# Rebuilding the first aggregation of a two-layer graph and expert kernel

### Which function is being tuned?

```python
x = x + _L0_gnn_ref(_layernorm(x), adj, L0_gnn_w)
x = x + _L0_ffn_ref(_layernorm(x)[None], ...)[0]     # 16 experts, top 2
x = x + _L1_gnn_ref(_layernorm(x), adj, adj, ...)
x = x + _L1_ffn_ref(_layernorm(x)[None], ...)[0]     # 16 experts, top 2

def _L0_gnn_ref(x, adj, w):
    A = adj + jnp.eye(adj.shape[0], dtype=adj.dtype)
    deg = jnp.sum(A, axis=1)
    d_isqrt = jax.lax.rsqrt(deg)
    A_hat = A * d_isqrt[:, None] * d_isqrt[None, :]
    h = jnp.matmul(A_hat, x)
    return jax.nn.elu(jnp.matmul(h, w))
```

### What does the change do?

`x` is loaded in four parts between the adjacency tiles. GpSimd now normalises the tokens of a group and then, for each pair of row tiles, applies the degree's factor, all in place in `xagg`; VectorE's scaling is gone. VectorE copies three of eight turned banks instead of four of eight, ScalarE five. Products are opened per pair of row tiles (those of a group's first pair with half its columns), each turn of a tile carries two products' worth of columns from the waiting list, sorted by group, and the rest follow the last turn. The b1 turn moves behind four of these. The steps of the groups already aggregated are put at new places between the products; group 2's logits and gates come ahead of group 3's residual. ScalarE runs one small copy first, and the loops over row tiles are unrolled.

```diff
...
             return adj_flat[:, first:first + LATE_PIECE]
+        def dve_turns(t):
+            return t + (t + 1) // 2
+        def on_dve(t, q):
+            return q == 0 or (q == 1 and t % 2 == 0)
+        def evacuated(engine, t, q):
+            if on_dve(t, q):
+                engine.wait_ge(adjT_dve, dve_turns(t) + q + 1)
+            else:
+                first = 4 * t - dve_turns(t)
+                engine.wait_ge(adjT_act, first + q - (1 if t % 2 else 2) + 1)
         def window(table, kind, s, lo, hi, largest):
...
             more = []
-            for r in range(RING):
-                sp.dma_start(nat[:, r, :], adj[r * P:(r + 1) * P, :]).then_inc(nat_in[r], 16)
-                if r == 0:
-                    sp.dma_start(xres[:], x.rearrange("(t p) d -> p t d", p=P)).then_inc(x_in, 16)
+            def load_tile(t):
+                sp.dma_start(nat[:, t % RING, :], adj[t * P:(t + 1) * P, :]).then_inc(nat_in[t % RING], 16)
+            def load_x(g):
+                sp.dma_start(xres[:, g * GT:(g + 1) * GT, :],
+                             x[g * GW:(g + 1) * GW, :].rearrange("(t p) d -> p t d", p=P)).then_inc(x_in[g], 16)
+            load_tile(0)
+            load_tile(1)
+            load_x(0)
+            load_tile(2)
+            load_tile(3)
+            load_x(1)
             for dst, src in [
...
                 sp.dma_start(dst, src).then_inc(small_in, 16)
-            with sp.Fori(1, NT // RING) as i:
-                for r in range(RING):
...
+            for t in range(RING, NT):
+                sp.wait_ge(adj_turned, (t - RING + 1) * GT)
+                sp.wait_ge(deg_ready, t - RING + 1)
+                sp.wait_ge(nnz_ready, t - RING + 1)
+                load_tile(t)
+                if t in (RING, RING + 1):
+                    load_x(t - RING + 2)
             sp.wait_ge(adj_turned, NT * GT)
...
                 G.tensor_scalar(v, v, -1.0, None, ALU.mult).then_inc(signal, 1)
-            for g in range(NG):
-                r, d, m = (a[:, g * GT:(g + 1) * GT] for a in (rstd, dis, shift))
+            def normalised_tokens(g):
+                r, v = rstd[:, g * GT:(g + 1) * GT], shift[:, g * GT:(g + 1) * GT]
                 pool.wait_ge(input_stats_ready, g + 1)
-                steps.inc(G.tensor_scalar(m, mv[:, g * GT:(g + 1) * GT, 1], EPS, None, ALU.add))
-                steps.wait()
...
+                steps.inc(G.tensor_scalar(v, mv[:, g * GT:(g + 1) * GT, 1], EPS, None, ALU.add))
+                steps.wait()
+                steps.inc(G.tensor_tensor(r, v, neg_half[:], ALU.pow))
+                steps.wait()
+                for t in range(g * GT, (g + 1) * GT):
+                    steps.inc(G.tensor_scalar(xagg[:, t, :], xres[:, t, :], mv[:, t, 0:1], rstd[:, t:t + 1],
+                                              ALU.subtract, ALU.mult))
+            def scaled_pair(p):
+                d = dis[:, 2 * p:2 * p + 2]
+                pool.wait_ge(deg_ready, 2 * p + 2)
+                steps.inc(G.tensor_scalar(d, deg[:, 2 * p:2 * p + 2], 1.0, None, ALU.add))
+                steps.wait()
+                steps.inc(G.tensor_tensor(d, d, neg_half[:, 0:2], ALU.pow))
+                steps.wait()
+                for t in (2 * p, 2 * p + 1):
+                    last = G.tensor_scalar(xagg[:, t, :], xagg[:, t, :], dis[:, t:t + 1], None, ALU.mult)
+                last.then_inc(xs_ready, 1)
+            for p in range(NT // 2):
+                if p % 2 == 0:
+                    normalised_tokens(p // 2)
+                scaled_pair(p)
             send_tokens(0)
...
             more = []
-            with act.Fori(0, NT // RING) as i:
-                for r in range(RING):
...
+            act.wait_ge(consts, 1)
+            nc.scalar.copy(wide[0:1, 0, 0:1], neg_half[0:1, 0:1]).then_inc(table_warm, 1)
+            act.wait_ge(table_warm, 1)
+            for t in range(NT):
+                act.wait_ge(nat_in[t % RING], (t // RING + 1) * 16)
+                nc.scalar.activation(junkA, nat[:, t % RING, :], ACT.Copy,
+                                     accum_out=deg[:, t:t + 1]).then_inc(deg_ready, 1)
+                for q in range(GT):
+                    if not on_dve(t, q):
+                        act.wait_ge(adj_turned, t * GT + q + 1)
+                        nc.scalar.copy(adjT[:, q * GT:(q + 1) * GT, t * P:(t + 1) * P],
                                        bank[4 + q][:, :].rearrange("p (a b) -> p a b", a=GT)).then_inc(adjT_act, 1)
-                    act.wait_ge(deg_ready, i * RING + r + 1)
+                act.wait_ge(deg_ready, t + 1)
             def aggregated_out(l, g):
...
             def after_aggregation(l):
-                for s in range(NG + 2):
+                for s in range(NG + 1):
+                    if l == 0 and s == NG - 1:
+                        tokens_out(l, s - 1)
+                        xnT_out(l, s - 1)
                     if s < NG:
...
                         elu_halves(l, s)
-                    if 1 <= s <= NG:
+                    if s >= 1 and not (l == 0 and s == NG - 1):
                         tokens_out(l, s - 1)
...
                     dve.wait_ge(signal, t0 // GT + 1)
-            def scaled_tokens(g):
-                dve.wait_ge(xs_scale, g + 1)
...
+            def count_row(t):
+                V.tensor_scalar(junkV, nat[:, t % RING, :], 0.0, 0.0, ALU.is_gt, ALU.add,
+                                accum_out=nnz[:, t:t + 1]).then_inc(nnz_ready, 1)
+            def turned_out(t):
+                for q in range(GT):
+                    if on_dve(t, q):
                         dve.wait_ge(adj_turned, t * GT + q + 1)
...
                                       bank[4 + q][:, :].rearrange("p (a b) -> p a b", a=GT)).then_inc(adjT_dve, 1)
-                    dve.wait_ge(nnz_ready, t + 1)
-                    if g >= 1 and r == 0:
...
+            for t in range(NT):
+                dve.wait_ge(nat_in[t % RING], (t // RING + 1) * 16)
+                if t < NT - 1:
+                    count_row(t)
+                    turned_out(t)
+                else:
+                    turned_out(t)
+                    count_row(t)
+                dve.wait_ge(nnz_ready, t + 1)
+                if t % GT == 1:
+                    dve.wait_ge(x_in[t // GT], 16)
+                    layer_stats(xres, t // GT * GT, input_stats_ready)
             run(V.tensor_scalar(over[:], nnz[:], float(TOP), None, ALU.is_gt))
...
                 for s in range(NG + 1):
+                    if l == 0 and s == NG - 1:
+                        gate_group(l, s - 1)
                     if s < NG:
...
                     if s >= 1:
-                        gate_group(l, s - 1)
+                        if not (l == 0 and s == NG - 1):
+                            gate_group(l, s - 1)
                         rank_group(l, s - 1)
...
                                              start=(j == first), stop=(j == last)) for j in tiles]
-            def adj_rows(g, beside):
-                for r in range(RING):
-                    t = g * RING + r
-                    pe.wait_ge(nat_in[r], (g + 1) * 16)
+            def turn_tile(t, beside):
+                pe.wait_ge(nat_in[t % RING], (t // RING + 1) * 16)
+                for q in range(GT):
+                    if t >= 1:
+                        evacuated(pe, t - 1, q)
+                    for b in range(GT):
+                        last = T.transpose(bank[4 + q][:, b * P:(b + 1) * P],
+                                           nat[:, t % RING, (q * GT + b) * P:(q * GT + b + 1) * P], ident[:])
+                    last.then_inc(adj_turned, 1)
+                    for item in beside[q * len(beside) // GT:(q + 1) * len(beside) // GT]:
+                        aggregate(*item)
+            seen = [0]
+            def pair_in(p):
+                while seen[0] <= p:
                     for q in range(GT):
-                        if t >= 1:
-                            pe.wait_ge(adjT_dve if q < 2 else adjT_act, 2 * (t - 1) + q % 2 + 1)
...
+                        evacuated(pe, 2 * seen[0] + 1, q)
+                    pe.wait_ge(xs_ready, seen[0] + 1)
+                    seen[0] += 1
+            def aggregate(p, j, lo, hi, signal=False):
+                pair_in(p)
+                g = lo // GT
+                if j == LAST_TILE:
+                    for b in range(lo % GT, (hi - 1) % GT + 1):
+                        T.matmul(bank[g][:, b * P:(b + 1) * P], xagg[:, g * GT + b, :], ident[:],
+                                 start=False, stop=False)
+                product = T.matmul(bank[g][:, (lo - g * GT) * P:(hi - g * GT) * P], xagg[:, j, :],
+                                   adjT[:, j, lo * P:hi * P], start=(j == 0 and lo % GT == 0), stop=(j == LAST_TILE))
+                if signal:
+                    product.then_inc(agg_done[0], 1)
+            LAST_TILE = NT - 1
+            def opened_by(p):
+                items = []
+                for g in range(NG):
```

(122 more changed lines are left out.)

### What does the profiler show before the change?

One profiled execution on the slowest core, in us unless ns is written; L12 is line 12 of the kernel. 1 busy time (PEld: TensorE's weight loads), 2 busy tenths in 40 slices (PEclk: granted clock), 3 DMA queues, 4 the chain that ended last, 5 costly groups with the idle time before them and its releaser, 6 DMA issues. The chain is left out here.

```text
span 474.5 us, 7879 instructions
## 1 busy us (share of the span) xinstructions
PE 326.1 (69%) x1751; PEld 235.9 (50%) x1752; DVE 285.9 (60%) x1028; ACT 187.6 (40%) x397; POOL 203.7 (43%) x313
## 2 busy tenths in 40 slices
PE   3666999999654887776720499999840088888910
PEld 2544555565343676565620245444440088888910
DVE  1999785247778467767778880007778134444507
ACT  3779374154321056767762412212420123333400
POOL 2022020100777846777852430000577536766830
PEclk9989899999955578989975589999955579999965
DMA  8697440320114444555405046000173656766635
GB/s 290 262 370 272 167 178 0 111 68 1 46 51 118 102 126 134 155 145 143 121 17 176 0 161 194 0 1 0 38 223 107 168 154 214 228 223 221 202 94 188
DMA packets 50591, 64.91 MB, mean 137 GB/s; under 512 B 7332, under 2 KB 38481, under 8 KB 48512
## 3 DMA queue, kind: packets, MB, share of 16 engines
q1 hardware_dynamic: 33728, 39.57, 26.9%
q10 hardware_dynamic: 12096, 16.52, 10.6%
q0 software_dynamic: 4736, 8.47, 5.7%
HBM read 41.89 MB, written 12.94 MB: 116 GB/s over the span
## 5 line engine op out<-in xcount | busy, mean ns | idle before, releaser
L1187 PE MATMUL bank<-adjT,xagg 128*128 128x512 f32 x256 | 122.5, 607 | 2.3 <-DVE xagg L843 2.0
L505 POOL DMA_INDIRECT dispatched<-xmoe,pos x64 | 63.8, 997 | 101.9 <-DVE pos L932 83.6
L532 POOL DMA_INDIRECT expert_out<-slot_out,dest x84 | 85.6, 1019 | 19.2 <-issue 9.9
L1187 PEld LDWEIGHTS bank<-adjT,xagg 128*128 128x128 f32 x256 | 45.5, 194 | 39.7 <-issue 39.3
L1200 PE MATMUL bank<-ident,region 128*128 128x128 f32 x256 | 39.9, 303 | 20.3 <-DVE adjT L860 9.9
L1200 PEld LDWEIGHTS bank<-ident,region 128*128 128x128 f32 x256 | 34.1, 157 | 38.0 <-issue 28.2
L1321 PE MATMUL bank<-slotT,adjT 128*128 128x128 f32 x336 | 46.1, 282 | 0.0
L1310 PE MATMUL bank<-region,hbuf 128*128 x168 | 30.8, 309 | 18.5 <-ACT hbuf L726 14.6
L1321 PEld LDWEIGHTS bank<-slotT,adjT 128*128 128x128 f32 x336 | 42.6, 199 | 0.0
L1329 PE MATMUL bank<-ident,slot_in 128*128 128x128 f32 x84 | 24.4, 293 | 25.8 <-DMA slot_in<-dispatched 22.8
L1159 DVE TENSOR_TENSOR hbuf<-adjT,bank 128x256 f32<-128x256 f32 x42 | 17.7, 421 | 38.9 <-ACT adjT L783 36.9
(11 more groups left out here) (167 smaller groups left out, 484.8 us busy)
## 6 DMA issues: line engine op xcount, KB each, us to landing
region<-in_adj_dram SPq DMA_DIRECT2D x16, 1024.0 KB, 6.4
adjT<-region ACTq DMA_DIRECT2D x42, 256.0 KB
slot_in<-dispatched SPq DMA_DIRECT2D x84, 65.0 KB
region<-in_L_ffn_w_dram ACTq DMA_DIRECT2D x42, 128.0 KB, 2.1
region<-in_L_ffn_w_dram SPq DMA_DIRECT2D x2, 2048.0 KB, 11.1
dispatched<-fill_rows SPq DMA_DIRECT2D x32, 65.0 KB, 3.5
region<-expert_out SPq DMA_DIRECT2D x4, 512.0 KB, 5.6
adjT<-expert_out SPq DMA_DIRECT2D x4, 512.0 KB, 5.6
```

What stands on the lines that cost most here:

```text
L505: G.indirect_dma_start(out=dispatched, out_offset=bass.IndirectOffsetOnAxis(ap=pos[:, k, t:t + 1], axis=0), in_=xmoe[:, t, :], in_offset=N ...
L532: G.indirect_dma_start(out=expert_out, out_offset=bass.IndirectOffsetOnAxis(ap=dest[:, h:h + 1], axis=0), in_=slot_out[:, h, :], in_offset ...
L1187: return [lambda j=j: T.matmul(bank[g][:], xagg[:, j, :], adjT[:, j, g * GW:(g + 1) * GW], start=(j == first), stop=(j == last)) for j in ...
```

### What were the times without the change?

| | before |
|---|---|
| median of 3 runs | 476.1 us (475.66 to 477.2) |
| span of the profiled execution | 474.5 us |
| busy, PE | 326.1 us (69%) |
| busy, DVE | 285.9 us (60%) |
| busy, ACT | 187.6 us (40%) |
| busy, POOL | 203.7 us (43%) |

### What was expected?

TensorE was taken to bound the first stage, then two near-equal chains the slot loop, the last group's deciding. About 9.5 us from less TensorE idle time minus 2 coming back gave 7.5 us gained: 468.5 us, range 460.5 to 476.5.

### Faster or slower?

New time over old: 1.0099, so slower.

With the change the kernel took 480.53 us (480.11 to 480.94), against 475.88 us before (475.62 to 477.2) on the same chip: a ratio of 1.0099 with a 95% interval of 1.0078 to 1.0120, so 4.65 us slower. The profiled execution took 480.11 us, with a span of 478.3 us.

What follows compares the result with a forecast made beforehand.

Steps and rivals of the forecast that it cites:

- The bound: First stage up to the first send: held by TensorE, with 22.6 us idle; then two chains reach the slot loop nearly together.
- the second chain: Path to the slot loop: last group aggregated, plus 39 us of routing, gates, table and bias.
- VectorE's saving: First stage: VectorE loses 8 copies (5.5 us) and all scaling; a tile costs near 4 us, turning ends near 73 us.
- The step that failed: First aggregation: TensorE's 22.6 us of idle time shrink to 12 or 13, last product 9 or 10 us earlier.
- the sum: Whole kernel: 9.5 us from the earlier last product minus 2 us coming back gives 7.5 us gained, the rest untouched.
- The products left over: End of turning in the first stage: about 38 of 64 products still left.
- What was to come back, about 2 us: After the gain: TensorE waits for ranks and GpSimd pauses between groups, losing about 2 us.
- The other side: First stage: TensorE stalls on unscaled or uncopied pairs, last product no earlier, group 2's routing adds 3 us: 479 us; slower 0.14.

### Why was the prediction wrong?

The forecast was 468.5 us, faster by some 7.5; measured were 480.53, slower by 4.65.

**What made the kernel slower.** TensorE's last product of the first aggregation ended 3.0 us later (127.9 us instead of 124.8), where it was to end 9 or 10 us earlier, and everything up to the slot loop hung on it: in the changed kernel and in all four variants of it the third group's sends began 11.35 us after that product. The first slot began 2.3 us later. The stretch between the two, 41.7 us instead of 42.5, gained next to nothing from the earlier sends, because GpSimd's four adds of beta, 4.9 us, came to lie beside the end of VectorE's slot table, where a cast of 47 elements took 5.47 us instead of 0.27 and the table was ready at 164.8 us instead of 156.9. With the adds alone put behind the table the stretch took 38.9 us and the kernel 476.3 us, no different from the kernel before (ratio 1.001, 0.997 to 1.005). The collision is not the only cause of the loss, though: with it left in and one of TensorE's waits removed (group 1's turn of its normalised tokens moved later, 475.2 us) the kernel was no slower than before either. The missing gain is TensorE's waits and its slower clock, below.

**The bound was read rightly.** TensorE held the first stage, with 22.7 us of idle time up to its last product, and the slot loop waited for sends, table and bias that ended near each other. That the table was one of three close chains was visible before: ready at 156.9 us, sends over at 160.4, bias at 164.2. The prediction named the sends and the bias, and put the table into the second chain without giving its end.

**VectorE's saving came as forecast.** Turning was to end near 73 us and ended at 75.1 (before 88.6, which the prediction took for 90). TensorE's waits for copies, VectorE's scaled tokens and tiles, 22.2 us before, fell to 9.2, more than the forecast needed.

**The step that failed: TensorE's idle time was to shrink from 22.6 to 12 or 13 us, and so bring the last product forward by 9 or 10.** It is 22.1 us. The old waits went as said, and 12.8 us of new ones, which the sum put at nothing, took their place. Four, 9.9 us in all, are for the first pair of each group, which GpSimd scales in a chain of 7.0 us that starts only behind the group's second tile. One of 2.9 us is for group 1's normalised tokens: their turn stood one full product's time behind group 2's change of layout, while ScalarE still had group 2's ELU to do ahead of them. And TensorE's busy time grew by 3.7 us, to 105.8: its mean granted clock up to the end of turning was 0.91 (before 0.96), and after the 2.9 us wait it ran for a while at half speed, the lower of its two levels (four half products in 1.91 us instead of 1.03). That is the clock and not more work, since the same instructions took 99.0 us in a variant in which the clock was 1.00. With the statistics alone taken a tile earlier the waits for scaled tokens fell to 0.2 us (4.3 us of waiting for adjacency tiles came instead), the last product came 10.9 us earlier, and the kernel took 469.5 us. With group 1's turn alone moved ten entries later in the list, it took 475.2 us. With both, and the adds behind the table, TensorE's stage had a clock of 1.00 and ended at 113 us, and the kernel took 460.2 us. The mistake in the sum: the scaling was taken off VectorE and was not put, with its duration on GpSimd, on TensorE's path.

**The products left over were more.** I counted 38 of 64 products behind the last turn. By the lists it is 42, since the first turns find only a part of their share waiting. That is 4 x 0.86 us of TensorE's time (two instructions of 0.43 us each); it moves the work and adds none.

**What was to come back, about 2 us, did not come as forecast.** Of the gain at the last product, 2 us were to be lost again to waits for ranks and to pauses of GpSimd. The pauses came, 2.7 and 9.3 us, so sends that began 10.4 us earlier (14 forecast) ended only 0.9 us earlier. But counted from the last product the sends ended sooner, 31.6 us after it instead of 35.6, and the last group's positions came 19.1 us after it instead of 19.8. What took this back was the collision, 2.8 us, which the sum did not have. That the path through the last product decides was right.

**The other side was named in part.** The prediction's case for slower was that products wait for pairs not yet scaled, so that the last product comes no earlier, and that group 2's later routing adds 3 us: 479 us. The first half is what happened; I gave it too little weight. The second half is not: the routing added nothing, and that 479 lies near the measured time is luck, since the collision, which was in neither case, cost about as much.

**Open.** The difference at the first slot's turn in the two profiles is 2.3 us and at the end 3.8, so 1.5 us of the loss arise behind it. The first layer's loop from first to last returned row took 72.2 us before, 73.0 after, and 70.8 to 74.0 in the four experiments; what moves it was not tested.

### What carries over to other kernels?

When work moves from a busy engine to a free one, put its duration there on the path of whoever waits for it, from the moment its input exists: here the engine that got it was idle most of the time and still cost 9.9 us of waits, which statistics taken one tile earlier removed. When a stage's end moves, list what runs beside it at its new place; a few adds that had held up nobody before stretched a 0.3 us cast to 5.5 us. And when a step in TensorE's stream is moved, look at what the engine that makes its input has to do first: here the turn's input was ready late because ScalarE had another group's ELU ahead of it.

### What did the runs show of the hardware?

A VectorE cast of 1 x 47 elements from f32 to int32 took 5.46 to 5.49 us in the three executions in which it lay beside GpSimd's four adds in SBUF, ending with the last of them, and 0.17 to 0.28 us where no add lay beside it (the two executions with the adds put behind the table, the kernel before, and the second layer). A send alone does not hold it: with the adds behind the table it took 0.17 us at 157.51 us, inside the last send (157.04 to 158.00). A `tensor_tensor` of VectorE with one input from PSUM was not held up: 0.69 us at 162.57 us in the kernel before, inside the same adds (160.4 to 165.4). The Trainium skill's page "SBUF — State Buffer", section "Who interferes with whom", says that casts and copies can run in a mode that needs the port pair shared with GpSimd, that whoever comes first keeps it for the whole instruction, and that a VectorE instruction with at most one SBUF input outside such modes does not contend. The traces agree in that the cast was held and the form with a PSUM input was not, and differ in two points: the cast waited through four instructions, not one, and by the profile it had started 0.5 us ahead of the first add (158.98 and 159.50 us), though starts on GpSimd are rough there. That the shared ports are the reason is the page's rule; the runs show only that the adds are.

On GpSimd the scaling of a 128 x 128 tile took 797 ns with two operands per row and 609 ns with one (groups of the kernel after); VectorE's form before (last line) took 341 ns for both:

```profile
L618 POOL TENSOR_SCALAR xagg<-xres,mv,rstd 128x128 f32<-128x128 f32 x16 | 12.5, 797 | 0.4
L630 POOL TENSOR_SCALAR xagg<-xagg,dis 128x128 f32<-128x128 f32 x16 | 9.6, 609 | 0.8
```

```profile
L843 DVE TENSOR_SCALAR xagg<-xres,rstd,shift 128x128 f32<-128x128 f32 x16 | 4.4, 341 | 0.0
```

That is 1.41 us a tile on GpSimd against 0.34 on VectorE. The Trainium skill's "GPSIMD Engine Reference", section "Engine selection", advises VectorE for elementwise work and calls GpSimd's forms with one input roughly line-rate; these rows agree with the advice and show a form with one tensor input at more than twice VectorE's time.
